# Layer ends worked in halves, and layer 1's relative bias moved from TensorE products into the maxima on VectorE

## The edit

In layer 1 the two bias products per tile of scores go away. VectorE takes the maximum with `tensor_tensor_reduce`, which adds the bias and takes the maximum in one instruction; there is one for each of the two heads (512 columns) where one reduction took both heads (1024 columns), and each writes the sums to an unused tile. The bias is read backwards from one table, followed by zeros for the other half of the keys, so three tables of 256 columns for each head become one of 384 and one of 256. At the end of each layer the last heads' normalisation, turning, projection and update are done in two halves of the rows, each with its own wait, and the result is stored by two transfers. Layer 0's last expert product now stands ahead of the last turning, and the order of many steps within the lists of all engines is changed in both layers. The diff below is cut to its core; the reordered lists are left out except for the ends.

```diff
+    def scalar_kept_last(act, r):
+        act.wait_ge(s["pv_done"], 3 * NG0)
+        if r == 0:
+            act.wait_ge(s["turned"], NG0 - 1)
+        nc.scalar.activation(halved(ot[:], r), halved(o, r), ACT.Copy).then_inc(s["o_kept"], 1)
+    def tensor_turned_last(pe, r):
+        pe.wait_ge(s["o_kept"], NG0 + r)
+        pe.wait_ge(s["exp_done"], STEPS)
+        for i in range(HALVES):
+            t = r + NO * i
+            ins = nc.tensor.transpose(st[:, r, i * P:(i + 1) * P], ot[:, t * P:(t + 1) * P], k["id"])
+        ins.then_inc(s["turned"], 1)
+    def last(r):
+        return st[:, r, 0:OWN].rearrange("p (t j d) -> p t j d", t=HALVES, j=G)
+    def vector_inverse_last(dve, r):
+        dve.wait_ge(s["turned"], NG0 + r)
+        nc.vector.reciprocal(r_last[:, r], last(r)[:, :, :, D0]).then_inc(s["r_ready"], 1)
+    def vector_normalise_last(dve, r):
+        dve.wait_ge(s["r_ready"], NG0 + r)
+        nc.vector.tensor_tensor(z0[:, r::NO, H - G:H, :], last(r)[:, :, :, 0:D0],
+                                r_last[:, r].unsqueeze(3).to_broadcast([P, HALVES, G, D0]), ALU.mult
+                                ).then_inc(s["z_ready"], 1)
...
-def update(nc, m, tag, nt, x, s, acc, th, gated, s_ready, acc_ready):
+            "weighed": s["weighed"], "gate": gate, "gate_done": s["gate_done"], "up_done": s["up_done"]}
+def update(nc, m, tag, acc, th, gated, parts, acc_ready):
     sem = m.sems(tag, "th_ready gate_ready gated x_ready")
     def scalar(act):
         acc_ready(act)
-        nc.scalar.activation(th[:], acc[:], ACT.Tanh, scale=0.5).then_inc(sem["th_ready"], 1)
+        nc.scalar.activation(th, acc[:], ACT.Tanh, scale=0.5).then_inc(sem["th_ready"], 1)
     def vector_gate(dve):
-        acc_ready(dve)
         dve.wait_ge(sem["th_ready"], 1)
-        nc.vector.scalar_tensor_tensor(th[:], th[:], 1.0, acc[:], ALU.add, ALU.mult
+        nc.vector.scalar_tensor_tensor(th, th, 1.0, acc[:], ALU.add, ALU.mult
                                        ).then_inc(sem["gate_ready"], 1)
-    def vector(dve):
+    def vector_gated(dve, r):
+        x, s, rows, ready = parts[r]
         dve.wait_ge(sem["gate_ready"], 1)
-        s_ready(dve)
-        nc.vector.scalar_tensor_tensor(gated[:], s, 0.5, th[:], ALU.mult, ALU.mult
+        ready(dve)
+        nc.vector.scalar_tensor_tensor(gated[:, rows], s, 0.5, th[:, rows], ALU.mult, ALU.mult
                                        ).then_inc(sem["gated"], 1)
-        dve.wait_ge(sem["gated"], 1)
-        nc.vector.tensor_tensor(x, x, gated[:], ALU.add).then_inc(sem["x_ready"], 1)
-    return {"scalar": scalar, "vector_gate": vector_gate, "vector": vector,
-            "x_ready": sem["x_ready"]}
+    def vector_add(dve, r):
+        x, s, rows, ready = parts[r]
+        dve.wait_ge(sem["gated"], r + 1)
+        nc.vector.tensor_tensor(x, x, gated[:, rows], ALU.add).then_inc(sem["x_ready"], 1)
+    return {"scalar": scalar, "vector_gate": vector_gate, "vector_gated": vector_gated,
+            "vector_add": vector_add, "x_ready": sem["x_ready"]}
...
-        def tensor_turn(pe):
-            pe.wait_ge(att["z_ready"], NG0)
-            for t in range(NT):
-                ins = nc.tensor.transpose(zt[:, t * P:(t + 1) * P], z0[:, t, :, :], k["id"])
+        def tensor_turn(pe, r):
+            pe.wait_ge(att["z_ready"], NG0 + r)
+            pe.wait_ge(att["max_taken"], STEPS)
+            pe.wait_ge(moe["up_done"], UNITS0)
+            for i in range(HALVES):
+                ins = nc.tensor.transpose(zt[r][:, i * P:(i + 1) * P], z0[:, r + NO * i, :, :], k["id"])
             ins.then_inc(g["zt_ready"], 1)
-        def scalar_turned(act):
-            act.wait_ge(g["zt_ready"], 1)
-            nc.scalar.activation(zts[:], zt, ACT.Copy).then_inc(g["zts_ready"], 1)
-        def tensor_out_bias(pe):
+        def scalar_turned(act, r):
+            act.wait_ge(g["zt_ready"], r + 1)
+            nc.scalar.activation(zts[:, r, :], zt[r], ACT.Copy).then_inc(g["zts_ready"], 1)
+        def tensor_out_bias(pe, r):
             pe.wait_ge(moe["gate_done"], UNITS0)
+            pe.wait_ge(moe["weighed"], E0 - 1)
             loaded["rows"](pe)
-            for t in range(NT):
-                nc.tensor.matmul(proj_out[:, t, :], w["ones"], w["proj0_b"], start=t == 0, stop=False)
-        def tensor_out(pe):
-            pe.wait_ge(g["zts_ready"], 1)
-            for t in range(NT):
-                ins = nc.tensor.matmul(proj_out[:, t, :], zts[:, t * P:(t + 1) * P], w["proj0"],
-                                       start=False, stop=t == NT - 1)
+            for i in range(HALVES):
+                nc.tensor.matmul(proj_out[r][:, i, :], w["ones"], w["proj0_b"], start=i == 0, stop=False)
+        def tensor_out(pe, r):
+            pe.wait_ge(g["zts_ready"], r + 1)
+            for i in range(HALVES):
+                ins = nc.tensor.matmul(proj_out[r][:, i, :], zts[:, r, i * P:(i + 1) * P], w["proj0"],
+                                       start=False, stop=i == HALVES - 1)
             ins.then_inc(g["out_ready"], 1)
...
-            att["tensor_turned"](pe, NG0 - 1)
             moe["tensor_down"](pe, E0 - 1, loaded["down"])
-            tensor_turn(pe)
-            tensor_out_bias(pe)
-            tensor_out(pe)
+            att["tensor_turned_last"](pe, 0)
+            att["tensor_turned_last"](pe, 1)
+            tensor_out_bias(pe, 1)
+            tensor_turn(pe, 0)
+            tensor_turn(pe, 1)
+            tensor_out_bias(pe, 0)
+            tensor_out(pe, 0)
+            tensor_out(pe, 1)
...
+            att["vector_inverse_last"](dve, 0)
+            att["vector_inverse_last"](dve, 1)
+            att["vector_normalise_last"](dve, 0)
+            att["vector_normalise_last"](dve, 1)
             moe["vector_accumulate"](dve, E0 - 1)
             upd["vector_gate"](dve)
-            upd["vector"](dve)
+            upd["vector_gated"](dve, 0)
+            upd["vector_add"](dve, 0)
+            upd["vector_gated"](dve, 1)
+            upd["vector_add"](dve, 1)
...
+    sums = m.sb("a1_sums", [P, 2, S], F16)
+    tables = [han[:, part * HAN_LOW:(part * 2 + 3) * H * P].rearrange("p (h n) -> p h n", h=H)
+              for part in range(2)]
+    tables[0] = tables[0][:, :, P:]
+    def bias_rows(h, i):
+        first = h * 3 * P + (i + 2) * P - 1
+        base = han[:, first:first + 1]
+        return bass.AP(base.tensor, base.offset,
+                       [base.ap[0], [HAN - 1 - first, 2], [-1, 2 * P]])
...
     def tensor_scores(pe, p, i):
-        if p == 0:
-            tables_loaded(pe)
         if i == 0:
             pe.wait_ge(s["q_high"], p + 1)
             pe.wait_ge(s["k_high"], p + 1)
@@ -1452,20 +1523,25 @@
         else:
             pe.wait_ge(s["max_taken"], NO * p + 1)
         for a in range(2):
-            nc.tensor.matmul(smax[:, a, :], qh[half(a), p % 3, i * P:(i + 1) * P],
-                             kh[half(a), p % 3, :], start=True, stop=False)
-        for a in range(2):
-            ins = nc.tensor.matmul(smax[:, a, 0:(i + 1) * P], k["anti16"],
-                                   han[:, 2, 2 * p + a, (1 - i) * P:2 * P], start=False, stop=True)
+            ins = nc.tensor.matmul(smax[:, a, :], qh[half(a), p % 3, i * P:(i + 1) * P],
+                                   kh[half(a), p % 3, :], start=True, stop=True)
         ins.then_inc(s["smax_ready"], 1)
     def vector_maximum(dve, p, i):
         dve.wait_ge(s["smax_ready"], NO * p + i + 1)
         if p == 0:
-            dve.wait_ge(s["preset"], 2)
+            dve.wait_ge(s["preset"], 3)
+            tables_loaded(dve)
         if p >= 2:
             dve.wait_ge(s["row_ready"], p - 1)
-        nc.vector.reduce_max(mx[:, p % 2, i, 0:P:D1], smax, AXX).then_inc(s["max_taken"], 1)
+        if NO * p + i >= 1:
+            dve.wait_ge(s["max_taken"], NO * p + i)
+        for a in range(2):
+            ins = nc.vector.tensor_tensor_reduce(
+                sums[:, a].rearrange("p (b n) -> p b n", b=2),
+                smax[:, a].rearrange("p (b n) -> p b n", b=2), bias_rows(2 * p + a, i), 1.0,
+                LOWEST, ALU.add, ALU.max, mx[:, p % 2, i, a * D1:a * D1 + 1])
+        ins.then_inc(s["max_taken"], 1)
...
+    def tensor_weighted_last(pe, i):
+        p = NP - 1
+        pe.wait_ge(s["lo_ready"], 2 * p + 2)
+        pe.wait_ge(s["v_done"], p + 1)
+        turned(pe, p)
+        if i == 1:
+            pe.wait_ge(s["exp_done"], 2 * NP)
+        for a in range(2):
+            h, ob = 2 * p + a, o_last[i][:, a, :]
+            for c in range(NT):
+                cols = slice(c % 2 * OWN + i * P, c % 2 * OWN + (i + 1) * P)
+                low, high = pl[:, p % 2, c // 2, a, cols], ph[:, p % 2, c // 2, a, cols]
+                nc.tensor.matmul(ob, low, v1[:, c, h, 0:DV], start=c == 0, stop=False)
+                nc.tensor.matmul(ob[:, 0:D1], high, v1[:, c, h, DV:], start=False, stop=False)
+                ins = nc.tensor.matmul(ob, high, v1[:, c, h, 0:DV], start=False, stop=c == NT - 1)
```

(177 more changed lines are left out.)

586 lines of the change are left out of this document (282 added, 304 removed).

## The program it belongs to

```python
x = L0_attn_x                                  # 4 x 512 x 128
xn = _layernorm(x)
s = _L0_attn_ref(xn, ...)                      # 16 heads of 8, block mask, one global key, projection
g = _silu(_L0_ffn_ref(xn, ...))                # 8 experts, top 2
x = x + s * g
xn = _layernorm(x)
s = _L1_attn_ref(xn, ...)                      # 16 heads of 64, relative bias, projection
g = _silu(_L1_ffn_ref(xn, ...))                # 15 experts top 3, and a shared one
x = x + s * g
# in _L1_attn_ref:
scores = jnp.einsum('bhid,bhjd->bhij', q, k) * scale
rel = jnp.arange(t)[None, :] - jnp.arange(t)[:, None] + (t - 1)
scores = scores + rel_bias[rel].transpose(2, 0, 1)[None]
attn = jax.nn.softmax(scores, axis=-1)
```

## The kernel as it stood

| | |
|---|---|
| median of 3 runs | 194.7 us |
| profiled execution, its own time | 194.8 us |
| its span, slowest core | 192.9 us |
| busy share PE, DVE, ACT, POOL | 89%, 70%, 63%, 60% |
| 125 to 145 us, layer 1: PE, DVE, ACT, POOL busy | 20.00, 14.11, 15.33, 12.12 us |
| 145 to 165 us: the same | 20.00, 14.52, 15.27, 10.67 us |
| 165 to 180 us: the same | 15.00, 9.94, 12.10, 10.93 us |
| 105 to 125 us, between the layers: the same | 17.84, 16.29, 8.95, 4.47 us |
| 186 to 193 us, the end: the same | 3.76, 3.06, 0.73, 0.00 us |

### Its profile

One profiled execution on the slowest core, in us unless ns is written; L12 is line 12 of the kernel. 1 busy time (PEld: TensorE's weight loads), 2 busy tenths in 40 slices (PEclk: granted clock), 3 DMA queues, 4 the chain that ended last, 5 costly groups with the idle time before them and its releaser, 6 DMA issues. The chain is left out here.

```text
span 192.9 us, 4779 instructions; the slowest of 8 cores (189.6 to 192.9 us)
## 1 busy us (share of the span) xinstructions
PE 172.0 (89%) x1857; PEld 110.7 (57%) x1857; DVE 136.0 (70%) x289; ACT 121.1 (63%) x212; POOL 115.0 (60%) x138
## 2 busy tenths in 40 slices
PE   5867889988988899698959978999999999999993
PEld 1333243553635355454547545678787787877892
DVE  0849699889798988642536778875775786786254
ACT  3452646756894979358723163888579567977931
POOL 8948157646889367949493710092936804956840
PEclk9999699999999999889999999999999999999999
DMA  4892389950032002010286000000000000000000
GB/s 122 209 312 75 58 166 270 200 209 2 2 112 82 0 3 82 16 42 0 31 202 260 2 2 3 0 0 3 0 3 3 0 3 0 5 3 0 3 3 29
DMA packets 10790, 12.15 MB, mean 63 GB/s; under 512 B 584, under 2 KB 8952, under 8 KB 10384
## 3 DMA queue, kind: packets, MB, share of 16 engines
q1 hardware_dynamic: 10624, 11.57, 22.4%
q10 hardware_dynamic: 144, 0.28, 0.4%
HBM read 11.67 MB, written 0.17 MB: 61 GB/s over the span
## 5 line engine op out<-in xcount | busy, mean ns | idle before, releaser
L1520 POOL TENSOR_TENSOR a_pl<-a_p,a_ph 128x1024 f16<-128x1024 f32 x16 | 33.9, 2132 | 21.5 <-ACT a_ph L1516 21.3
L668 POOL TENSOR_TENSOR e_hid<-e_th,e_up 128x512 f32<-128x512 f32 x15 | 20.5, 1367 | 16.5 <-issue 8.7
L539 ACT ACTIVATE a_pt<-bank 128x1024 f32<-128x1024 f32 (+2 forms) x24 | 21.2, 882 | 8.8 <-PE bank L526 8.7
L1468 DVE TENSOR_REDUCE a_mx<-bank 128x2 f16<-128x1024 f32 x16 | 19.7, 1230 | 7.3 <-PE bank L1458 7.0
L691 PE MATMUL bank<-w_down,e_hid 128*128 128x128 f32 x128 | 17.7, 296 | 4.9 <-POOL e_hid L668 2.5
L481 DVE TENSOR_REDUCE a_top<-bank 128x2 f16<-128x384 f32 (+2 forms) x24 | 19.0, 822 | 1.6 <-PE bank L463 0.9
L691 PEld LDWEIGHTS bank<-w_down,e_hid 128*128 128x128 f32 x128 | 16.1, 205 | 6.7 <-POOL e_hid L668 3.4
L1510 ACT ACTIVATE a_p<-bank 128x1024 f32<-128x1024 f32 x16 | 16.3, 1022 | 3.5 <-PE bank L1501 2.7
L1516 ACT ACTIVATE a_ph<-a_p 128x1024 f16<-128x1024 f32 x16 | 16.9, 1053 | 0.2
L634 DVE TENSOR_SCALAR e_gate<-bank,more 128x512 f32<-128x512 f32 x16 | 11.9, 745 | 6.3 <-PE bank L96 6.3
L93 PE MATMUL bank<-xh,w_guh 128*128 128x512 f16 x32 | 12.5, 390 | 3.2 <-DVE q L382 2.1
(11 more groups left out here) (230 smaller groups left out, 510.5 us busy)
## 6 DMA issues: line engine op xcount, KB each, us to landing
han<-rb_scratch SPq DMA_DIRECT2D x3, 1024.0 KB, 13.9
w_gu<-in_gu SPq DMA_DIRECT2D x8, 256.0 KB, 6.6
w_late<-in_late SPq DMA_DIRECT2D x16, 128.0 KB, 3.1
w_e<-in_e SPq DMA_DIRECT2D x2, 1024.0 KB, 9.8
w_down<-in_down SPq DMA_DIRECT2D x1, 1024.0 KB, 10.1
more<-in_more SPq DMA_DIRECT2D x1, 553.0 KB, 4.0
first<-in_first ACTq DMA_DIRECT2D x1, 269.5 KB, 3.8
x<-in_x SPq DMA_DIRECT2D x1, 256.0 KB, 3.6
```

What stands on the lines that cost most here:

```text
L539: nc.scalar.activation(pt[:, c % 3, 2 * pair:2 * pair + 2, 0:w], st[:, :, 0:w], ACT.Exp, scale=scale).then_inc(s["exp_done"], 1)
L668: nc.gpsimd.tensor_tensor(hid[:, u % 4, :], th[:, u % 3, :], up[:, u % 3, :], ALU.mult).then_inc(s["hid_done"], 1)
L1468: nc.vector.reduce_max(mx[:, p % 2, i, 0:P:D1], smax, AXX).then_inc(s["max_taken"], 1)
L1520: nc.gpsimd.tensor_tensor(pl[:, p % 2, u], p32[:, p % 2, u], ph[:, p % 2, u], ALU.subtract).then_inc(s["lo_ready"], 1)
```

## Timing with the edit

Run time went up by 3.1%.

The changed kernel takes 200.79 us (median of 4 runs, 200.06 to 201.03) beside 194.91 us for the kernel before in the same comparison: ratio 1.0307, 95% interval 1.0244 to 1.0369. It is 3% slower, and lies outside the predicted range.

The account below looks back on a forecast made before the run. The prediction took TensorE to bound layer 1 from about 125 to 186 us, with chains of waits at both layers' ends and layer 1's start. It summed 2.7 - 0.5 + 0.7 + 0.6 = 3.5 us, giving 191.2 us, range 187.8 to 195.2.

Parts of the forecast that it names:

- The bias products leave TensorE's path: Layer 1, TensorE's full stretch: 32 bias products go, worth about 3.1 us, counted as 2.7 us saved.
- the maxima cost 0.5 us of it back: Layer 1, VectorE: some 3 us more busy time, with about 5 us free in every 20; 0.5 us counted for later maxima.
- The add-and-maximum costs what an addition costs: Layer 1, VectorE: an addition of 512 columns takes 686 ns, so a pair should take 1.4 to 1.5 us.
- The strongest way to the other side: Layer 1: instruction at twice 686 ns, VectorE gets 24 us more and bounds, about 200 us; slower by over 1% 0.11.
- Both ends in halves: Kernel's end: first half's steps hide behind the second, 0.7 us saved; layer 0's end: expert's steps come forward, 0.6 us saved.
- The reordering counts 0, give or take 2: Both layers, lists elsewhere than the ends: the reordering and the smaller tables together counted as 0, give or take 2 us.

## Review

### Why the prediction was wrong

The main cause of the slower kernel is one move in VectorE's list that the prediction priced at nothing. Layer 1's last six routing steps, which make the experts' weights, were put behind the second pair's maxima; before, five stood ahead of them and the sixth between them. In their new place they meet GpSimd's first low halves, and the two steps that read two tiles of SBUF take 2.08 and 1.32 us instead of 0.19 and 0.18; TensorE waits 2.67 us for the routing weights, and on seven of eight cores its clock then falls to 1.2 GHz, for about 3.4 us on five and twice that on two. With the six steps put ahead of the maxima and all else as changed, layer 1 went from between 86.8 and 89.4 us to 84.6 us on every core, the median span of the cores from 195.5 to 191.8 us, and the ratio to the kernel before from 1.0307 to 1.0016. With the order kept and only GpSimd held back until the weights are made, the two steps take 0.19 us each, layer 1 takes 84.9 us and the ratio is 1.0135. So this move carries 3.7 of the 4.5 us by which the median span of the cores grew, from 191.0 us before to 195.5.

That it is GpSimd's instructions that hold them shows in that run, and in the ends: the slow steps end at 124.26 and 126.34 us, GpSimd's two instructions at about 124.2 and 126.30, and a one-input step between them keeps its 0.26 us for two. The Trainium skill has this rule, in SBUF — State Buffer, section Who interferes with whom: a VectorE instruction with two SBUF inputs contends with a GpSimd instruction that reads SBUF, for a shared port pair that is an exclusive lock. The trace agrees: a step of 0.19 us, begun 0.09 us after a GpSimd instruction of 2.13 us, took 2.08 us.

Point by point:

- **The bias products leave TensorE's path, worth 2.7 us, and the maxima cost 0.5 us of it back.** Right. With the bias alone moved, the lists as before, the kernel took 192.24 us, ratio 0.9815, and layer 1 was 1.85 us shorter on all cores, where the two terms come to 2.2. The whole gain is 3.6 us by the ratio, with an interval from 2.3 to 4.9, and 2.4 us by the median span of the cores; what lies beyond layer 1's 1.85 us was not taken apart.
- **The add-and-maximum costs what an addition costs, 1.4 to 1.5 us for two heads.** Right: 687 ns each. VectorE's work in the maxima grew by only 1.1 us, from 19.7 to 20.8, and not by 3, since two in a row start 0.61 us apart.
- **The strongest way to the other side, an instruction of twice that length, 200 us.** The time came out near there, for another reason; the instruction had no part in it.
- **Both ends in halves, 0.7 and 0.6 us saved.** Wrong: both ends got longer. From the start of the last tile's maxima to the last addition, layer 1 took 15.9 us before and 16.6 after (16.0 with the bias alone moved). In layer 0, from the start of the last hidden tile (the last unit of the experts' hidden values, made on VectorE) to the last addition, cores whose clock held took 6.9 us before and 8.8 after. Of these 1.9 us, 0.9 are the hidden tile, which takes 1.59 instead of 0.69 us beside GpSimd's; 0.8 lie between the tile's end and the accumulation, which now stands behind the last turning and began after 3.0 us instead of 2.1; and 0.1 are that the multiplications and additions in halves take 0.42 us each on 256 columns against 0.69 on 512, so four cost more than two. The halves were not tried without the new lists.
- **The reordering counts 0, give or take 2.** This is the step that failed. The routing move costs 2.2 us in layer 1 where the clock holds (86.8 against 84.6) and 3.8 to 4.8 where it falls, more than the 2 us allowed on either side. The other new lists and the halves of layer 1 cost 1.6 more (84.6 against 83.0 with the bias alone).

How much layer 0 adds is known only roughly. With all of layer 0 put back as before, the kernel took 200.29 us instead of 200.79, the ratio was 1.0142 instead of 1.0307, and the median span of the cores 194.7 us instead of 195.5. In the profiles layer 0 ended at 105.3 us on average, against 104.6 before: the end that grew by 1.9 us takes back more than the new lists gain ahead of it. ScalarE waits in layer 0 for a weight load, up to 2.1 us on a core that ends late, but with that step moved back the waits were gone and the ratio the same (1.0293 against 1.0307, and 1.0007 against 1.0016). The latest ends go with TensorE's clock: cores that spent some 10 us at 1.2 GHz in layer 0 ended it at 107.4 to 110.1 us. Such scatter is not new: over all runs the slowest core lies on average 3.1 us above the mean of the eight in the changed kernel, and 2.3 and 2.9 us in two sets of 13 runs of the kernel before.

### What to carry to other kernels

When a change comes with new lists of steps, read each step that moved against what runs beside it in its new place: a 0.2 us step with two SBUF inputs, put beside 2 us GpSimd instructions, waits them out, and whoever needs its result waits too. Price such a change in its parts; here the part with the clear saving was worth 1.9% (1.2 to 2.5%), and the lists and halves that came with it cost 4 to 5%. In a stretch that TensorE bounds, a gap can cost more than its length: the wait of 2.67 us cost 2.2 us where the clock held and 3.8 to 4.8 us where it fell behind it.

### What the runs showed of the hardware

- An instruction that adds and takes the maximum, 512 columns from a PSUM bank with a backwards-read SBUF operand, shows as two records, 687 ns and 80 to 90 ns; the second runs beside the next one, so that a pair starts 0.61 us apart.
- Where no core's clock fell ahead of the last 10 us, layer 1 took the same time on all eight cores to within 0.1 us (84.8, 83.0, 84.6 and 84.9 us in four kernels). With the wait of 2.67 us, which was the same on every core, the clock fell on seven cores and held on one, in three kernels that have this wait, and layer 1 took 86.8 to 89.9 us.
- GpSimd's low half took 2.13 us whether VectorE waited beside it or not. What the meeting cost fell on VectorE, which came second. The other way round it falls on GpSimd: at the end of layer 0 before, VectorE's last hidden tile starts first, at 99.02 us, and takes its 0.69 us, and the addition that GpSimd starts behind it takes 1.77 us, on all eight cores, where the six before it took 1.26 to 1.28 (timeline of GpSimd, core 2):

```profile
99.07 1.77 POOL L711 TENSOR_TENSOR acc<-acc,n_xn 128x512 f32<-128x512 f32 x1
```
